# Causal attention regrouped by key/value head, and a cheaper threshold search shared by two heads, in a fused two-layer kernel

**Profile.** The page is one execution under the profiler, slowest core; times in us unless marked ns, Lnnn a source line. Parts: engine busy times, 40 slices in busy tenths (PEclk is TensorE's granted clock), DMA queues, the critical chain, the costliest instruction groups (busy, mean ns, idle before and its releaser), DMA issues.

```text
span 6031.2 us, 100564 instructions
## 1 busy us (share of the span) xinstructions
PE 3091.4 (51%) x22800; PEld 1807.0 (30%) x22800; DVE 3437.0 (57%) x8676; ACT 2992.8 (50%) x7070; POOL 3725.6 (62%) x10291
## 2 busy tenths in 40 slices
PE   6878888887612322232232233233242322369998
PEld 3455555554301211121121112122121211234443
DVE  5556666663555667567566656767667676630001
ACT  0145555551156655666665566666676666610000
POOL 7777777776667777777777777665656666400000
PEclk8889999998855655566566556566565666689999
DMA  2221212113300000000000000000000000020002
GB/s 73 66 56 45 51 41 50 48 39 74 87 17 10 10 19 10 10 16 13 10 10 19 10 10 17 8 8 14 8 14 7 8 14 7 3 89 7 7 0 63
DMA packets 352318, 161.05 MB, mean 27 GB/s; under 512 B 289200, under 2 KB 309936, under 8 KB 351824
## 3 DMA queue, kind: packets, MB, share of 16 engines
q1 hardware_dynamic: 273616, 115.32, 8.0%
q0 software_dynamic: 11648, 33.05, 1.8%
q10 hardware_dynamic: 66560, 8.39, 0.9%
HBM read 111.04 MB, written 45.61 MB: 26 GB/s over the span
## 4 chain that ended last, share of the span: by engine, by line
POOLq 25%; POOL 17%; issue 17%; PE 13%; DVE 2%; DMA 1%; DVEq 0%; ACT 0%; SPq 0%; ACTq 0%
PE banks L1234 6%; POOLq L793 5%; POOLq L395 4%; PE banks L1242 3%; POOLq L391 3%; POOL p L765 2%; POOL p L768 2%; PE banks L1170 1%; POOLq L856 1%; POOLq L808 1%; POOL lo L775 1%; PE banks L231 1%; POOL p L784 1%; POOLq L803 1%; POOLq L795 1%
## 5 line engine op out<-in xcount | busy, mean ns | idle before, releaser
L671 ACT ACTIVATE junk<-S,nt 128x256 bf16<-128x256 f32 (+6 forms) x1568 | 1280.5, 818 | 1027.6 <-POOLq L808 906.4
L550 PE MATMUL banks<-identf,P 128*128 128x128 f32 x4608 | 820.0, 312 | 1731.1 <-DVE P L1073 1675.2
L550 PEld LDWEIGHTS banks<-identf,P 128*128 128x128 f32 x4608 | 583.8, 161 | 1882.1 <-issue 1585.4
L942 DVE TENSOR_SCALAR_CACHE_REDUCE S<-banks 128x128 f32<-128x128 f32 (+7 forms) x512 | 382.5, 753 | 572.5 <-PE banks L537 571.1
L535 PE MATMUL banks<-K,Q 128*128 128x512 bf16 (+3 forms) x1536 | 498.0, 385 | 360.4 <-DMA K<-qkT 294.1
L620 ACT ACTIVATE PT<-banks 128x512 f32<-128x512 f32 (+3 forms) x1024 | 460.2, 478 | 317.4 <-PE banks L550 311.1
L567 PE MATMUL banks<-PT,V 128*32 128x128 f32 x9216 | 602.5, 300 | 25.1 <-ACT PT L620 24.9
L1073 DVE SCALAR_TENSOR_TENSOR P<-S,theta,E 128x128 f32<-128x128 f32 (+7 forms) x512 | 439.7, 862 | 189.5 <-issue 88.4
L563 PE MATMUL banks<-PT,zeroV 128*32 128x128 f32 x1536 | 211.5, 368 | 590.8 <-ACT PT L620 522.3
L638 ACT ACTIVATE P<-banks,nmax 128x128 f32<-128x128 f32 (+7 forms) x512 | 377.1, 737 | 274.7 <-DVE nmax L913 220.3
L913 DVE TENSOR_REDUCE nmax<-banks 128x1 f32<-128x128 f32 (+7 forms) x512 | 386.4, 755 | 173.1 <-PE banks L537 126.8
(11 more groups left out here) (230 smaller groups left out, 7695.4 us busy)
## 6 DMA issues: line engine op xcount, KB each, us to landing
Q<-qkT SPq DMA_DIRECT2D x512, 64.0 KB, 2.1
K<-qkT SPq DMA_DIRECT2D x512, 32.0 KB, 1.9
qkT<-parts SPq DMA_DIRECT2D x96, 160.0 KB, 2.4
attended<-O ACTq DMA_DIRECT2D x64, 128.0 KB, 2.5
o<-attended SPq DMA_DIRECT2D x32, 256.0 KB, 3.4
gate_up_weights<-dq_res POOLq DMA_DIRECT2D x32, 224.0 KB, 2.3
w_gu<-gate_up_weights SPq DMA_DIRECT2D x14, 512.0 KB, 9.0
xin<-in_x SPq DMA_DIRECT2D x16, 256.0 KB, 2.8
```

The source lines that it names most:

```text
L550: mm = nc.tensor.transpose(pt_ps(m)[:, c, :], b["P", n % 2][:, at:at + P], identf[:, :])
L671: nc.scalar.activation(b["junk", (n + k) % 2][:, 0:cols], b["S", k][:, r, x:x + cols], func, accum_out=b[result, k][:, r, j:j + 1], **more ...
L942: dve.tensor_scalar(b["S", k][:, r, x:x + width(j)], s_ps(n)[:, 0:width(j)], 1.0, None, ALU.mult, ALU.max, accum_out=b["max", k][:, r, j:j ...
```

**Timings so far.**

| | before |
|---|---|
| time, median of 3 (range) | 6048.96 us (6047.1 to 6060.88) |
| profiled execution: span | 6031.2 us |
| busy: TensorE / VectorE / ScalarE / GpSimd | 3091.4 / 3437.0 / 2992.8 / 3725.6 us |
| layer 0 attention, about 340 to 1376 us | TensorE busy 905.7 of 1036 us, granted clock 0.91 |
| layer 0 output and layer 1 projection | to about 1656 us |
| layer 1 attention | to about 5346 us |
| feed-forward and output | to the end |

**Reference program.**

```python
xn = layernorm(x)
x = x + attention0(xn) + lora_ffn(xn)      # layer 0: causal softmax attention, 4 query heads per k/v head
xn = layernorm(x)
x = x + attention1(xn) + swiglu_nf4(xn)    # layer 1

# attention1: draft = q k^T with the causal mask;
#   _, keep = top_k(draft, 128)            # the 128 largest scores of a row stay
#   attn = softmax(q k^T / sqrt(16) + mask(keep, causal)); out = attn @ v
# swiglu_nf4: gate, up (1792 x 512) and down (512 x 1792) are 4-bit codes with an
#   absmax for each 64 weights: w = NF4_CODE[q] * absmax; out = (silu(g) * u) @ down^T
```

**Modification.** Layer 0 attention goes by unit, the four query heads of one key/value head (16 units, four buffers of K and Q). A first pass makes scores with queries on partitions only for their row maximum. The maximum, negated and split into three bfloat16 parts, is turned and enters the second pass as a product of rank 3; that pass makes the scores with keys on partitions, so its exponential feeds the product with V with no transpose of probabilities, and a column of ones in V sums the rows. In layer 1 the threshold search keeps probe and both ends as (position, value) pairs. The ends start as virtual points at a distance FAR times kappa, so the flags for an end that was never set go away, and the Sign sum is used unscaled. One `bracket` of GpSimd serves both heads of a wave, after the whole Sign pass instead of after each half. The target count moves from 124.5 to 124. GpSimd loads the codes of the next tile ahead of decoding the present one, decodes three chunks of down before attention 1 without entering a barrier (it only waits for the other engines' fifth), and eleven chunks inside the waves.

```diff
-DOWN_EARLY = 5
-POOL_JOINS = 4
+DOWN_EARLY = 3
+UNITS = 2 * KV
+STEPS = [(p, c) for p in range(NB // 2) for c in range(2 * p + 2)]
+NSTEP = len(STEPS)
+LAST_STEP = [max(s for s, (q, _) in enumerate(STEPS) if q == p) for p in range(NB // 2)]
...
+def max_chunks():
+    halves = [[], []]
+    for j in range(NB):
+        for lo in range(0, P * (j + 1), 512):
+            wide = min(512, P * (j + 1) - lo)
+            together = min(4, 512 // wide)
+            for h in range(0, 4, together):
+                halves[j // 4].append((j, lo, wide, tuple(range(h, h + together))))
+    return halves
...
+CHUNKS_AT = chunk_steps()
+PARTS_AT = [next(s for s in range(NSTEP) if len(CHUNKS[0]) - 1 in CHUNKS_AT[s]), LAST_AT]
+TURN_MAX_AT = [PARTS_AT[0] + 2, PARTS_AT[1] + 2]
+RING = 4
+GROUP_BUFFERS = 4
+POOL_JOINS = 6
+TARGET = TOP - 4.0
+FROZEN = 8.5
+FAR = 1000.0
...
@@ -410,24 +449,34 @@
         def dequantise_gate_up(pool, b):
             nc.gpsimd.memset(b["token"][:, :], 0.0)
             pool.drain()
...
+            def load(m, c, u):
+                q_d, am_d = ((gate_q, gate_am), (up_q, up_am))[m]
+                k, cols = u % 2, slice(u * DQ, (u + 1) * DQ)
+                pool.dma_start(b["q", k][:, :], q_d[bass.ts(c, P), cols]).then_inc(sem(f"dq_moved{k}"), 16)
+                for h in range(2):
+                    pool.dma_start(b["am", k][64 * h:64 * h + 64, :],
+                                   am_d[bass.ds(c * 2 + h, 1), cols].to_broadcast([64, DQ])).then_inc(sem(f"dq_moved{k}"), 16)
+            def tile(m, c, u, following):
+                k, n, cols = u % 2, (c + m * KC) * 2 + u // 2, slice(u * DQ, (u + 1) * DQ)
+                if following:
+                    load(*following)
+                pool.wait_ge(sem(f"dq_moved{k}"), n * 64 + 48)
+                nc.gpsimd.tensor_tensor(b["token"][:, :], b["token"][:, :], b["token"][:, :], ALU.mult)
+                dequantise(pool, nc.gpsimd, b["q", k][:, :], b["am", k][:, :], b["res", k][:, :],
+                           b["sign"][:, :], b["mag"][:, :], b["acc"][:, :])
+                pool.dma_start(w_d[m][bass.ds(c, 1), :, cols].rearrange("a p n -> (a p) n"),
+                               b["res", k][:, :]).then_inc(sem(f"dq_moved{k}"), 16)
...
-                        pool.dma_start(b["q", k][:, :], q_d[bass.ts(c, P), cols]).then_inc(sem(f"dq_moved{k}"), 16)
-                        for h in range(2):
-                            pool.dma_start(b["am", k][64 * h:64 * h + 64, :],
-                                           am_d[bass.ds(c * 2 + h, 1), cols].to_broadcast([64, DQ])
-                                           ).then_inc(sem(f"dq_moved{k}"), 16)
-                        pool.wait_ge(sem(f"dq_moved{k}"), n * 64 + 48)
-                        nc.gpsimd.tensor_tensor(b["token"][:, :], b["token"][:, :], b["token"][:, :], ALU.mult)
-                        dequantise(pool, nc.gpsimd, b["q", k][:, :], b["am", k][:, :], b["res", k][:, :],
-                                   b["sign"][:, :], b["mag"][:, :], b["acc"][:, :])
-                        pool.dma_start(w_d[m][bass.ds(c, 1), :, cols].rearrange("a p n -> (a p) n"),
-                                       b["res", k][:, :]).then_inc(sem(f"dq_moved{k}"), 16)
+                        tile(m, c, u, (m, c, u + 1) if u < 3 else (m, c + 1, 0))
+                for u in range(4):
+                    tile(m, KC - 1, u, (m, KC - 1, u + 1) if u < 3 else (1, 0, 0) if m == 0 else None)
             for k in range(2):
                 pool.wait_ge(sem(f"dq_moved{k}"), 64 * 4 * KC)
...
@@ -673,8 +728,8 @@
             def signs(k, w, rnd):
+                act.wait_ge(sem("t_ready_1"), CREDIT + w * 3 + rnd + 1)
                 for r in range(2):
-                    act.wait_ge(sem("t_ready_1"), CREDIT + (w * 3 + rnd) * 2 + (r + 1))
...
@@ -742,70 +797,38 @@
                     square(n, 1, 1)
                 over_waves(act, wave1)
-        def bracket(eng, e, b, tmp, k, rs, signed):
...
-            target = TOP - 3.5
-            up, down, dlo, dclo, dhi, dchi, move, step = (b[f"{tmp}{n}"][:, rs, 1:NB] for n in range(1, 9))
-            c = {n: b[n, k][:, rs, 1:NB] for n in STATE}
+        def bracket(eng, e, b, tmp, k, rs):
             ts, tt = e.tensor_scalar, e.tensor_tensor
-            cnt = b["cnt", k][:, signed, 1:NB]
-            tt(cnt, cnt, b["cols"][:, signed, 1:NB], ALU.add)
+            probe, ends = b["probe", k][:, rs, :, 1:NB], b["ends", k][:, rs, :, :, 1:NB]
+            flag, move, gap = b[f"{tmp}flag"][:, rs, :, 1:NB], b[f"{tmp}move"][:, rs, :, :, 1:NB], b[f"{tmp}gap"][:, rs, :, 1:NB]
+            heads = rs.stop - rs.start
+            value = probe[:, :, 1, :]
+            ts(flag[:, :, 0, :], value, -FROZEN, None, ALU.is_gt)
+            ts(flag[:, :, 1, :], value, FROZEN, None, ALU.is_lt)
+            for end in range(2):
+                tt(move[:, :, end], probe, ends[:, :, end], ALU.subtract)
             eng.drain()
-            tt(cnt, cnt, b["half"][:, signed, 1:NB], ALU.mult)
+            for end in range(2):
+                tt(move[:, :, end], move[:, :, end],
+                   flag[:, :, end:end + 1, :].to_broadcast([P, heads, 2, NB - 1]), ALU.mult)
             eng.drain()
-            ts(up, c["cnt"], TOP + 0.25, None, ALU.is_gt)
-            ts(down, c["cnt"], TOP - WINDOW + 0.75, None, ALU.is_lt)
-            ts(step, c["cnt"], 1.0, -target, ALU.mult, ALU.add)
-            ends = ((dlo, c["t"], c["lo"], up), (dclo, c["cnt"], c["clo"], up),
-                    (dhi, c["t"], c["hi"], down), (dchi, c["cnt"], c["chi"], down))
-            for d, new, old, _ in ends:
-                tt(d, new, old, ALU.subtract)
+            tt(ends, ends, move, ALU.add)
             eng.drain()
-            for d, _, _, flag in ends:
-                tt(d, d, flag, ALU.mult)
-            tt(step, step, c["kap"], ALU.mult)
-            tt(c["blo"], c["blo"], up, ALU.add)
-            tt(c["bhi"], c["bhi"], down, ALU.add)
-            tt(move, up, down, ALU.add)
+            tt(gap, ends[:, :, 0], ends[:, :, 1], ALU.subtract)
...
-            eng.drain()
-            ts(both, both, 1.0, 1.0, ALU.min, ALU.mult)
-            tt(span, span, ahead, ALU.mult)
-            ts(counts, counts, 1.0, 1.0, ALU.max, ALU.mult)
-            tt(off, off, step, ALU.subtract)
+            ts(gap[:, :, 1, :], gap[:, :, 1, :], 1.0, 1.0, ALU.max, ALU.mult)
+            tt(gap[:, :, 0, :], gap[:, :, 0, :], value, ALU.mult)
             eng.drain()
             if eng is nc.gpsimd:
-                tt(counts, counts, b["minus"][:, rs, 1:NB], ALU.pow)
+                tt(gap[:, :, 1, :], gap[:, :, 1, :], b["minus"][:, rs, 1:NB], ALU.pow)
             else:
-                e.reciprocal(counts, counts)
+                e.reciprocal(gap[:, :, 1, :], gap[:, :, 1, :])
             eng.drain()
-            tt(span, span, counts, ALU.mult)
+            tt(gap[:, :, 0, :], gap[:, :, 0, :], gap[:, :, 1, :], ALU.mult)
             eng.drain()
-            tt(span, span, off, ALU.add)
+            tt(probe[:, :, 0, :], probe[:, :, 0, :], gap[:, :, 0, :], ALU.subtract)
             eng.drain()
-            tt(span, span, both, ALU.mult)
-            eng.drain()
-            tt(step, step, span, ALU.add)
-            eng.drain()
-            tt(step, step, move, ALU.mult)
-            eng.drain()
-            tt(c["t"], c["t"], step, ALU.add)
-            eng.drain()
-            if eng is nc.gpsimd:
-                ts(c["nt"], c["t"], -1.0, None, ALU.mult)
-                eng.drain()
...
+            g.tensor_scalar(b["kappa"][:, :], b["kappa"][:, :], FAR, 1.0, ALU.mult, ALU.mult)
+            pool.drain()
             def wave(w, k):
-                for r in range(2):
-                    rs = slice(r, r + 1)
-                    pool.wait_ge(sem("act_pass_1"), CREDIT + w * ACT_PASSES + (r + 1) * (NB - 1))
+                pool.wait_ge(sem("act_pass_1"), CREDIT + w * ACT_PASSES + PASS)
+                stand_alone(pool)
+                root = b["pmove"][:, :, 0, 0, 1:NB]
+                far = b["pmove"][:, :, 0, 1, 1:NB]
+                probe, ends = b["probe", k][:, :, :, 1:NB], b["ends", k][:, :, :, :, 1:NB]
+                g.tensor_tensor(root, b["ssq", k][:, :, 1:NB], b["half"][:, :, 1:NB], ALU.pow)
+                for end in range(2):
+                    g.memset(ends[:, :, end, 1, :], (2 - 4 * end) * FAR)
+                pool.drain()
+                for dst, tab in ((probe[:, :, 0, :], "quant"), (far, "kappa")):
+                    g.tensor_tensor(dst, root, b[tab][:, 1:NB].rearrange("p (a n) -> p a n", a=1).to_broadcast([P, 2, NB - 1]),
+                                    ALU.mult)
+                pool.drain()
+                for end, op in enumerate((ALU.subtract, ALU.add)):
+                    g.tensor_tensor(ends[:, :, end, 0, :], probe[:, :, 0, :], far, op)
+                g.tensor_scalar(b["nt", k][:, :, 1:NB], probe[:, :, 0, :], -1.0, None, ALU.mult)
+                pool.drain()
```

(311 more changed lines are left out.)

142 lines of the change are left out of this document (100 added, 42 removed).

**After the run.** New time over old: 3.5335, so slower.

| | before | after |
|---|---|---|
| time, median | 6048.03 us | 21376.32 us |
| ratio after / before | | 3.5335, 95% interval 3.5285 to 3.5385 |
| profiled execution: span | 6031.2 us | 21380.0 us |
| VectorE busy | 3437.0 us | 16256.3 us |
| first threshold of attention 1 | 1671 us | 1502 us |

The account below looks back on a forecast made before the run. GpSimd was taken to hold both moving stretches, before or after the change, with TensorE binding layer 0 attention before. The sum 6049 - 273 (start) - 190 (waves) - 15 (first wave) = 5571 us led to 5575 us, range 5450 to 5700.

Parts of the forecast that it names:

- the right path to a slower kernel: Attention 1: coarser search start leaves rows unsettled, sending waves into exact search, some 400 us each; slower given 0.06.
- two stray waves: Attention 1: two waves falling into the exact search of 16 rounds on 14 tiles would give about 6400 us.
- GpSimd's decoding as the limit: Before attention 1: TensorE waits for GpSimd's decoding; first threshold near 1398 us instead of 1671, minus 273 us.
- a unit of four heads: Layer 0 attention: a unit needs 36 to 45 us instead of 65, ending attention 320 us or more earlier.
- the 105 us for loading ahead: GpSimd, gate and up: about 3.3 us of wait saved on each of 32 tiles, ending near 1212 us.
- the end of the three chunks: GpSimd before attention 1: three down chunks take 184 us after gate and up, ending near 1396 us.
- a shared bracket: GpSimd in attention 1: about half the stages and one longer power, estimated at 9.5 to 10 us.
- The 14.7 us: GpSimd in attention 1 before the change: cost taken for a one-head bracket, so both heads cost 29 us.
- the tail of the wave: Attention 1: GpSimd's decoding, about 30 us, was to fit into the tail of a wave.
- the 29 us of waits: ScalarE, per wave: about 6 us for the start, then 8, 6 and 9 for brackets; late waves stay near 106 us.
- The unoverlapped first wave: Start of attention 1: the first wave, unoverlapped, was to give 15 us more.
- 18 waves at 11 us: Attention 1: eighteen waves were to gain 11 us each, entered in the sum as minus 190 us.

**Why the prediction was wrong.**

The prediction was 5575 us, faster with a chance of 0.93; the kernel takes 21376 us.

**The main cause.** Every one of the 32 waves of attention 1 runs the exact search, at about 495 us each: 21376.32 - 5531.59 = 15845 us, what half a count of the target is worth. In the profiles a wave takes about 598 us with the searches and 102.5 us without. The profile has 7168 MAX8 of the search and as many MATCH_REPLACE8, 2.14 us for a pair with its gaps ((5933.2 + 2400.1 + 5799.4 + 660.2 + 526.3) / 7168). The reason is arithmetic that can be read in the diff. The new `bracket` works with twice the distance of a count from the target and moves a row only while that is 8.5 or more: with a target of 124 it stops at counts 120 to 128. The test in `choose`, which the change leaves alone, accepts a row from 120.5 on. A row that stops at 120 is never moved again and never counts as settled, and one such row among the 1792 of a wave is enough. With a target of 124.5 the same 8.5 stops the search at 121 to 128, which fits the test. Three edits show it from both sides: the target at 124.5 gave 5531.59 us, the test lowered to take in 120 gave 5542.69 us, and the kernel before with its own search stopped at 120 took 21615.77 us. How many rows of a wave stop at 120 was not measured.

**The step that failed.** The prediction named the right path to a slower kernel, rows unsettled and waves in the exact search, at some 400 us each (measured 495). It put it down to a coarser start of the search, took two stray waves as its case (6400 us), and gave all of it 0.06. Its sum therefore has no term for the search at all. The step that failed is that it says nothing of the condition at which the search rests: it never compared the two windows, the one in which the search rests and the one that the next stage accepts. Poor convergence was not what happened: with 120 accepted, the unchanged search sends no wave back. And the event is not a stray one: the resting point that the test refuses was met in every wave, so in these runs the price was 32 waves or none.

**The start of attention 1.** The prediction put its first threshold at 1398 us, 273 us earlier, with TensorE's side ready sooner and GpSimd's decoding as the limit. The limit was right: the layer 0 attention came to its end about 304 us earlier (TensorE's first work for the output at 1080 us, 1384 us before), and ScalarE then stood 115 us for GpSimd. The attention itself was a little slower than forecast, 46 us for a unit of four heads against 36 to 45. The size of the gain was wrong: the threshold came at 1502 us, 169 us earlier. The term at fault is the 105 us for loading ahead, taken from the wait of 106.5 us at the token: GpSimd was to turn to the down chunks near 1212 us and did so at 1314. From there on the forecast holds, with 186 us to the end of the three chunks (forecast 184). Loading ahead was worth 24 us when it was undone alone. The rest reappears as idle time at the first drain behind the loads' issue (107.0 us, of which 16.0 stood there before), which held in each of 31 tiles until the loads just issued, those of the next tile, had landed: the next instruction started 0.3 to 0.6 us after the landing, which took 2.8 to 9.2 us. The flight of the data was not hidden; it stood in GpSimd's stream one tile sooner. The Trainium skill's "GPSIMD Engine Reference", section "When to use GPSIMD", says that for a DMA issued through GpSimd its own cores generate the descriptors. No run here shows how long that takes; the idle time ends with the landing, and so is no measure of it. A smaller part stays open: with the loads back at the head of each tile GpSimd still turned to the down chunks 23 us later than in the kernel before, and two profiles with the loads ahead differ by 10 us at that point.

**The waves.** With the target at 124.5 the waits of ScalarE in one wave were 5.4, 7.7, 6.1 and 8.4 us (forecast 6, 8, 6 and 9), and a shared bracket took 9.3 us, 8.9 in the mean (forecast 9.5 to 10). The 14.7 us that the prediction took for a bracket of one head is the distance of two starts of ScalarE around an unusually long one; the mean from first to last instruction was 12.3 us. Decoding fitted into the tail of the wave, as forecast. The wave came to 102.5 us, the same with and without decoding, where 106 was forecast. The term at fault is the 29 us of waits, taken as unchanged in the late waves: they fell from 31 to 26 us a wave, and these waves from 107 to 102.3 us. From its first threshold to the first product of the feed-forward, attention 1 took 3356 us (1511 to 4867) against 3685 (1671 to 5356): 329 us saved where 205 were summed. The unoverlapped first wave gave its 15 us; the next 17 gave 14.7 us each, not 11.

**The sum.** Without the searches the kernel takes 5531.59 us, 0.8% from the 5575 us forecast (the sum was 5571, and 18 waves at 11 us, which it puts at 190, are 198). That is in part luck: the start gave about 110 us less than forecast (160 us in this kernel's profile, not 273) and the waves about 120 us more.

**What to carry to other kernels.**

When a change rewrites an iteration, write down the set of states in which it rests and the set that the next stage accepts, and compare them at their edges, integer by integer: a fallback behind such a test costs all or nothing. A branch that never shows in the trace of before still needs a price and a condition before its chance is set. Issuing a load earlier hides its flight only if nothing behind the new place of the issue waits for it all the same; after such a move, look at the idle time at both places before the gain is counted.

**What the runs showed of the hardware.**

- On GpSimd the first drain behind the issue of a load held the engine until that load had landed, though no instruction there needed it: 107.0 us of idle time over 32 tiles, and in all 31 tiles that load ahead the next instruction started 0.3 to 0.6 us after the landing, which came 2.8 to 9.2 us after the issue. With the loads at the head of the tile about the same time stands as a wait for the DMA (117.3 us over 32).
- A power of 128x7 on GpSimd took 1.51 us undisturbed and one of 128x14 2.62 us (means in the bracket 1.54 and 2.89), while most of its other small operations stayed at 0.20 to 0.29 us at either width. Sharing a bracket between two heads saves every stage but this one, where two powers of one head would take 3.1 us.
- MAX8 and MATCH_REPLACE8 each took about 0.8 us on the average tile of 128x256 to 128x1024; with the gaps a pair cost 2.14 us.
- The grouped attention of layer 0 ran at a granted clock of 0.98, with TensorE busy 628 of 679 us, where the form before ran at 0.91 with 906 of 1036 us; the higher of the two levels, 2.4 GHz, was granted nearly throughout. Which property of the new stream brings that was not tried.
